# Second attention, half 0 beside the experts: masks and exponentials of a batch split over two expert steps

## The chip, the cores and the metric

The kernel runs on all 8 cores of one Trainium2 chip. Every core takes one of the eight sequences of the input (256 tokens of 128 channels) and computes it alone; nothing is exchanged. The metric is the device time of the slowest core in microseconds. The kernel before takes 234.88 us (median of 3 runs, 234.87 to 235.14).

## The reference, cut to what matters

Two layers stand behind each other, each an attention and a mixture of experts around a residual stream `x`. The change lies where the experts of layer 0 and the attention of layer 1 overlap.

```python
# layer 0, experts: 8 experts of 352 hidden columns, all computed for all tokens, weighted by the router
h = silu(xe @ w1[e]) * (xe @ w3[e]);  out = out + h @ w2[e]
x = x + gb * out
# layer 1, attention: 16 heads of 8 channels, 4 groups of keys and values
h = layernorm(x) * (1 + ca) + sa
Xr = rope(h);  Q, K, V = Xr @ W_q.T, Xr @ W_k.T, Xr @ W_v.T
scores = Q @ K.T / sqrt(8) + mask          # mask: -1e9 above the diagonal
attn = softmax(scores);  out = (attn @ V) @ W_o.T
x = x + ga * out
```

## The kernel before

The 256 tokens are worked on as two halves of 128 (h = 0 and 1). Every engine has a list of instructions written out by hand; an engine works its own list in order and waits at an instruction until semaphores reach a count. No scheduler moves anything.

**The experts of layer 0** (class `Experts0`) run in NU = 12 steps for each half, u = 0 to 11. In step u TensorE makes four products into a PSUM bank (`pe_up`, L821), ScalarE takes a tanh of them (`act_tanh`, L830), VectorE makes the gated product from it in two instructions (`dve_gate`, L838 and L842), and two steps later TensorE multiplies that by the second weights (`pe_down`, L853, DOWN = 2 steps behind). There are three banks for the first products (UPS = 3), so `pe_up` of step u needs the gate of step u - 3. When the gate of step 11 is done, TensorE makes the last `pe_down`, VectorE adds the result to x (`dve_x`, L860), and the layer norm ahead of the attention of half 1 begins with a product of the new x (`pe_mean`, L164).

**The attention of layer 1, half 0** runs in the gaps of the steps of half 1. Its 16 heads form four batches of four heads of 128 keys. For a batch n: `pe_scores` (L1005) at step A1_SCORES[n] = 5, 7, 8, 10; `dve_mask` (L1018, L1019) adds the mask on VectorE and takes the minimum of each row, one instruction with an accumulator read for each head; `act_exps` (L1029) makes four exponentials on ScalarE; `pe_turn` (L1044) transposes them; `act_turned` (L1051) copies the transposes to SBUF. The masks of batches 0, 1 and 2 follow the gate of steps 5, 7 and 8 on VectorE, that of batch 3 follows the last gate. The exponentials of batches 0, 1 and 2 follow the tanh of steps 6, 8 and 10 (A1_EXPS), those of batch 3 follow all of the steps. The transposes of batches 0 and 1 are at steps 8 and 10, and the copies of them on ScalarE too, behind the exponentials of that step.

**The semaphores at the change.** `dve_mask` counts `masked_done` up by one behind its last head, and `act_exps` waits for `masked_done` to reach n + 1 ahead of its first exponential. `act_exps` counts `exp_done` up behind its last head, and `pe_turn` waits for that. `dve_mask` of batch n waits for `exp_done` of batch n - 2 (two buffers), `pe_scores` of batch n for `masked_done` of batch n - 2 (two PSUM banks). The semaphores carry whole batches.

Lines of helpers are shared by both halves and all steps, so a step is found in the trace by its time. Step 8, for example, is the third from last with 96 rows instead of 128.

Of the kernel before, what the change touches and what calls it, by code (L numbers as in the profile page):

```python
# [93 lines left out]
def since(eng, sem, value):  # L94
    if value > 0:
        eng.wait_ge(sem, value)
# [202 lines left out]
class Attention0:  # L299
# [346 lines left out]
    def act_exps(self, act, g):  # L646
        if g in self.SHIFTS_DVE:
            act.wait_ge(self.shift_dve, self.SHIFTS_DVE.index(g) + 1)
        else:
            act.wait_ge(self.shift_pool, self.SHIFTS_POOL.index(g) + 1)  # L650
        act.activation(self.group(g), self.group(g), ACT.Exp).then_inc(self.exp_done, 1)
# [211 lines left out]
class Attention1:  # L863
# [142 lines left out]
                           start=True, stop=True)  # L1006
        mm.then_inc(self.s_done, 1)

    def dve_mask(self, dve, h, n):

        at, keys = self.count(h, n), self.KEYS[h]
        mask = self.mask[:, P:2 * P] if h == 0 else self.mask[:, 0:L]
        dve.wait_ge(self.s_done, at + 1)
        since(dve, self.exp_done, at + 1 - self.MASKED)
        for j, p, r, c in self.heads(h, n):
            cols = slice(keys * j, keys * j + keys)
            if j == 0:
                dve.memset(self.wait_cell[:, h, p:p + 1], 0.0)  # L1018
            op = dve.tensor_tensor_reduce(self.masked[:, at % self.MASKED, cols], self.s_ps[at % 2][:, cols], mask,  # L1019
                                          -D1 ** -0.5, -3.0 * NEG, ALU.add, ALU.min, self.low[:, h, p:p + 1])  # L1020
        op.then_inc(self.masked_done, 1)

    def act_exps(self, act, h, n):
        at, keys = self.count(h, n), self.KEYS[h]
        act.wait_ge(self.masked_done, at + 1)
        since(act, self.turn_done, at + 1 - self.SLOTS)
        for j, p, r, c in self.heads(h, n):
            cols = slice(keys * j, keys * j + keys)
            op = act.activation(self.probs[:, at % self.SLOTS, cols], self.masked[:, at % self.MASKED, cols], ACT.Exp, scale=-1.0,  # L1029
                                bias=self.low[:, h, p:p + 1])  # L1030
        op.then_inc(self.exp_done, 1)

    def turn_place(self, h, n):

# [423 lines left out]
def build(nc, k):  # L1458
# [20 lines left out]
    setup, a0, e0, a1, e1 = Setup(k), Attention0(k, norms), Experts0(k, norms), Attention1(k, norms), Experts1(k)  # L1479
# [3 lines left out]
    def hx(h):  # L1483
        return k.h[:, tokens(h)]
# [12 lines left out]
    A1_SCORES, A1_EXPS = (5, 7, 8, 10), (6, 8, 10)  # L1497

    @block.sync
    def _(sp):  # L1500
        sp.dma_start(k.x, d["x"]).then_inc(k.x_loaded, 16)
        setup.load(sp, 0)
        for g in range(QUADS):
            sp.dma_start(a0.w_qk[:, g], d["w_qk"][:, g]).then_inc(a0.qk_loaded[g], 16)
        sp.dma_start(a0.mlp_w, d["mlp_w"]).then_inc(a0.mlp_loaded, 16)
        a0.sp_windows(sp, 0)
        a0.sp_windows(sp, 1)
        a0.sp_windows(sp, 2)
        sp.dma_start(a0.w_v, d["w_v"]).then_inc(a0.v_loaded, 16)
        sp.dma_start(e0.gate_w, d["gate_w"]).then_inc(e0.small_loaded, 16)  # L1510
        sp.dma_start(e0.w_last, d["e0_last"]).then_inc(e0.small_loaded, 16)
        sp.wait_ge(setup.done, len(setup.PARTS))
        sp.wait_ge(a0.tabs, 2)
        for i in range(E0 // 2):
            sp.dma_start(e0.w[:, 2 * i:2 * i + 2], d["e0_w"][:, 2 * i:2 * i + 2]).then_inc(e0.w_loaded[i], 16)

        sp.wait_ge(a0.v_done, 2 * HALVES)
        sp.dma_start(a0.w_o, d["w_o0"]).then_inc(a0.o_loaded, 16)
        sp.dma_start(a1.flat, d["a1_w"]).then_inc(a1.w_loaded, 16)
        sp.dma_start(e1.pars, d["pars"]).then_inc(e1.pars_loaded, 16)  # L1520

        sp.wait_ge(a0.proj_done, HALVES * QUADS)
        sp.wait_ge(a0.hid_done, len(STEPS))
        for l in range(LY):
            sp.dma_start(e1.w[:, l], d["e1_w"][:, l]).then_inc(e1.w_loaded[l], 16)
        sp.wait_ge(e0.down_done, HALVES * NU)
        sp.dma_start(e1.b2, d["b2_rows"]).then_inc(e1.b2_loaded, 16)
        for h in range(HALVES):
            sp.wait_ge(e1.x_done, h + 1)
            sp.dma_start(k.out[tokens(h), :], e1.x[:, h, :]).then_inc(e1.stored, 16)  # L1530
        sp.wait_ge(e1.stored, 16 * HALVES)
# [50 lines left out]
    @block.scalar  # L1582
    def _(act):
        act.dma_start(cols.a, d["cols"]).then_inc(k.cols_loaded, 16)
        setup.act_first(act)
        act.dma_start(a0.rope[:, 0], d["rope0"][:, 0]).then_inc(a0.rope_loaded0, 16)
        act.dma_start(a0.rope[:, 1], d["rope0"][:, 1]).then_inc(a0.rope_loaded1, 16)
        setup.act(act)
        a0.act_distances(act)
        a0.act_softplus(act)  # L1590
        a0.act_tables(act)
        setup.load(act, 1)
        setup.load(act, 2)
        setup.act_table(act, ACT.Gelu)
        for g in range(QUADS):
            a0.act_scores(act, 0, g)
        a0.act_ta(act, 0)
        for n in range(STEPS_LOW):
            if n + 1 < STEPS_LOW:
                a0.act_ta(act, n + 1)  # L1600
            a0.act_gelu(act, n)
        for g in range(QUADS):
            a0.act_scores(act, 1, g)
        a0.act_ta(act, STEPS_LOW)
        for n in range(STEPS_LOW, len(STEPS)):
            at = n - STEPS_LOW
            if n + 1 < len(STEPS):
                a0.act_ta(act, n + 1)
            if at == BREAK + 1:
                setup.act_table(act, ACT.Gelu)  # L1610
            a0.act_gelu(act, n)
            if at == BREAK:
                for g in range(GROUPS // 2 + 1):
                    a0.act_exps(act, g)
            if at in (BREAK + 2, BREAK + 3):
                a0.act_turned(act, 2 * (at - BREAK - 2))

        for u in range(NU):
            for g in range(GROUPS // 2):
                if TAIL_EXPS[g] == u:  # L1620
                    a0.act_exps(act, GROUPS // 2 + g)
            e0.act_tanh(act, 0, u)
            for g in range(GROUPS // 2):
                if TAIL_EVEN[g] == u:
                    a0.act_turned(act, GROUPS // 2 + 2 * g)
        for u in range(NU):
            if u == A1_SCORES[0]:
                a1.act_round(act, 0)
            e0.act_tanh(act, 1, u)
            if u in A1_EXPS:  # L1630
                a1.act_exps(act, 0, A1_EXPS.index(u))
            if u - 3 in A1_SCORES[:2]:
                a1.act_turned(act, 0, A1_SCORES.index(u - 3))
        a1.act_exps(act, 0, a1.NB[0] - 1)
        a1.act_turned(act, 0, a1.NB[0] - 2)
        e1.act_rows(act)
        a1.act_turned(act, 0, a1.NB[0] - 1)
        a1.act_round(act, 1)
        a1.act_unscaled(act, 0, 0)
        for n in range(a1.NB[1] + 1):  # L1640
            if n < a1.NB[1]:
                a1.act_exps(act, 1, n)
            if n == 1:
                a1.act_o(act, 0)
            if n == a1.NB[1]:
                setup.act_table(act, ACT.Gelu)
            if n >= 2:
                a1.act_turned(act, 1, n - 2)
        e1.act_gelu(act, 0)
        a1.act_o(act, 1)  # L1650
        for g in range(1, NG):
            e1.act_gelu(act, g)

    @block.vector
    def _(dve):
# [125 lines left out]
        for u in range(NU):  # L1781
            if u == A1_SCORES[0]:
                a1.dve_split(dve, 0)
            e0.dve_gate(dve, 1, u)
            if u == 0:
                norms[0].dve_eps(dve, AT_A1)
            if u == 2:
                norms[0].dve_scale(dve, AT_A1, hx(0))
                norms[0].dve_modulate(dve, AT_A1, hx(0), 1, 0)
            if u == 3:  # L1790
                a1.dve_rotate(dve, 0)
            if u in A1_SCORES[:-1]:
                a1.dve_mask(dve, 0, A1_SCORES.index(u))
        a1.dve_mask(dve, 0, a1.NB[0] - 1)
        e0.dve_x(dve, 1)
        norms[1].dve_center(dve, AT_A1, x(1), hx(1))
# [392 lines left out]
```

## Time and profile before

| | us |
|---|---|
| median of 3 runs | 234.88 |
| the profiled execution, its own time | 234.21 |
| its span on the slowest core (core 6) | 232.3 |
| spans of the 8 cores | 230.9 to 232.3 |
| experts of layer 0, half 1, steps 6 to 11 with the last add to x (core 6) | 126.6 to 140.1 |
| busy over the span: TensorE, VectorE, ScalarE, GpSimd | 214.4, 157.7, 110.0, 66.9 |

Times of rows are microseconds from the start of the span; mean durations are marked ns. PE is TensorE's matmul, PEld its weight load, which runs ahead beside the matmuls; DVE is VectorE, ACT ScalarE. A row of the timeline has start, duration, engine, line, operation, and in brackets the idle time of the engine ahead of it with what ended it. "x4" merges instructions of one kind in a row. Tile names are those of the memory's first use: the tanh is `rope_parts<-bank`, the gate's second part `qk<-rope_parts,bank`, the masked scores and the exponentials both `logits_probs`, the copied transposes `qk<-bank`.

### The profile page before, as it was taken

The page shows a single profiled execution, that of the slowest core. Times are in us where ns is not written, and L with a number is a line of the kernel's source. Part 1 is how long each engine was busy: PE and PEld are TensorE (multiplying, and loading weights), DVE is VectorE, ACT ScalarE, POOL GpSimd, SP SyncE. Part 2 cuts the span into 40 slices and gives each one's busy share as a digit, 9 for nine tenths or more (in the row PEclk, how much of TensorE's full clock was granted, in tenths as well). Part 3 has the DMA queues.
Part 4 walks back from the last instruction along what each step waited for, and adds up shares of the span by engine and source line. Part 5 has one row for each costly group of instructions (what it writes and reads, how often), then busy time and mean ns, then how long its engine had stood idle before and what let it go on. Part 6 is the DMA issues. An engine that isn't in the chain of part 4 may idle for free.

```text
span 232.3 us, 5229 instructions; the slowest of 8 cores (230.9 to 232.3 us)
## 1 busy us (share of the span) xinstructions
PE 214.4 (92%) x1857; PEld 186.9 (80%) x1857; DVE 157.7 (68%) x619; ACT 110.0 (47%) x289; POOL 66.9 (29%) x109
## 2 busy tenths in 40 slices
PE   8998988899898996899999999999968999999994
PEld 7977955664695674899989987777868999999994
DVE  2378477467855689837888754486668778777774
ACT  5523223348723483201223644579453555566662
POOL 4678242001520513200310000013315234532540
PEclk9999999999999999999999999999999999999999
DMA  6759999600700059999000005000000000000000
GB/s 175 171 160 203 198 263 360 236 0 4 253 0 1 0 169 291 302 330 358 3 4 0 0 3 181 1 4 0 3 0 0 4 0 0 4 0 4 0 14 11
DMA packets 8361, 21.56 MB, mean 93 GB/s; under 512 B 1712, under 2 KB 6064, under 8 KB 7696
## 3 DMA queue, kind: packets, MB, share of 16 engines
q1 hardware_dynamic: 7616, 20.31, 29.6%
q10 hardware_dynamic: 720, 0.92, 1.4%
q8 instruction: 15, 0.25, 0.4%
q14 instruction: 10, 0.08, 0.1%
HBM read 18.21 MB, written 0.13 MB: 79 GB/s over the span
## 4 chain that ended last, share of the span: by engine, by line
PE 77%; DVE 12%; ACT 5%; issue 3%; POOL 2%; DVEq 0%; ACTq 0%
PE bank L1314 12%; PE bank L1340 12%; PE bank L821 8%; PE bank L592 7%; PE bank L138 4%; PE bank L608 4%; PE bank L853 4%; PE bank L454 3%; PE bank L499 3%; PE bank L727 2%; PE bank L564 2%; PE bank L1005 2%; PE bank L1077 2%; PE bank L741 2%; PE bank L131 1%
## 5 line engine op out<-in xcount | busy, mean ns | idle before, releaser
L1324 ACT ACTIVATE scores<-bank,pars 128x128 f32<-128x128 f32 x128 | 36.3, 370 | 26.0 <-PE bank L1314 26.0
L1340 PE MATMUL bank<-e_w,scores 128*128 128x128 f32 x256 | 33.9, 276 | 2.6 <-DVE scores L1368 2.2
L1314 PE MATMUL bank<-scores,e_w 128*128 128x128 f32 x256 | 34.3, 278 | 0.0
L1340 PEld LDWEIGHTS bank<-e_w,scores 128*128 128x128 f32 x256 | 31.1, 192 | 3.1 <-issue 2.6
L1314 PEld LDWEIGHTS bank<-scores,e_w 128*128 128x128 f32 x256 | 31.1, 192 | 0.2 <-issue 0.2
L821 PE MATMUL bank<-qk,e_w 128*128 128x128 f32 (+1 forms) x192 | 26.0, 278 | 0.0
L821 PEld LDWEIGHTS bank<-qk,e_w 128*128 128x128 f32 (+1 forms) x192 | 22.9, 182 | 0.7 <-issue 0.3
L592 PE MATMUL bank<-e_w,mlp_w 128*128 128x256 f32 (+4 forms) x88 | 20.7, 357 | 2.9 <-DVE e_w L579 1.5
L830 ACT ACTIVATE rope_parts<-bank 128x256 f32<-128x256 f32 (+1 forms) x24 | 9.1, 380 | 28.9 <-PE bank L821 24.2
L574 ACT ACTIVATE e_w<-bank 64x256 f32<-64x256 f32 (+4 forms) x22 | 7.4, 337 | 28.2 <-PE bank L564 28.2
L592 PEld LDWEIGHTS bank<-e_w,mlp_w 128*128 128x128 f32 x88 | 14.1, 189 | 8.0 <-ACT e_w L574 5.4
L186 POOL TENSOR_TENSOR rstd<-var_plus_eps,neg_half 128x1 f32<-128x1 f32 x6 | 3.3, 549 | 47.8 <-DVE var_plus_eps L182 47.8
L1268 POOL TENSOR_SCALAR scores<-scores,pars 128x128 f32<-128x128 f32 x24 | 10.7, 451 | 17.9 <-DVE scores L1275 17.9
L662 POOL TENSOR_TENSOR logits_probs<-logits_probs,inv_row_sum 128x256 f32<-128x256 f32 (+5 forms) x8 | 7.9, 993 | 26.7 <-DVE inv_row_sum L669 26.7
L579 DVE COPY e_w<-bank 64x256 f32<-64x256 f32 (+4 forms) x22 | 8.3, 379 | 10.0 <-PE bank L564 9.7
L1368 DVE SCALAR_TENSOR_TENSOR scores<-bank,r_comb,scores 128x128 f32<-128x128 f32 x30 | 10.4, 347 | 5.9 <-PE bank L1340 5.5
L1029 ACT ACTIVATE logits_probs<-logits_probs 128x128 f32<-128x128 f32 (+1 forms) x32 | 12.3, 445 | 4.2 <-DVE logits_probs L1019 4.1
L600 ACT ACTIVATE hidden<-bank,cols 128x512 f32<-128x512 f32 (+4 forms) x22 | 13.1, 594 | 1.4 <-PE bank L592 1.4
L608 PE MATMUL bank<-hidden,mlp_w 128*64 128x256 f32 (+4 forms) x88 | 12.7, 366 | 0.8 <-ACT hidden L600 0.8
L138 PE MATMUL bank<-spare 128*128 128x128 f32 x66 | 12.4, 336 | 1.0 <-DVE spare L1656 1.0
L838 DVE SCALAR_TENSOR_TENSOR rope_parts<-rope_parts,bank 128x256 f32<-128x256 f32 (+1 forms) x24 | 9.9, 414 | 4.9 <-ACT rope_parts L830 4.9
L467 DVE TENSOR_TENSOR e_w<-bank,rope 128x1024 f32<-128x1024 f32 x8 | 9.8, 1223 | 4.9 <-PE bank L454 4.7
(183 smaller groups left out, 429.3 us busy)
## 6 DMA issues: line engine op xcount, KB each, us to landing
e_w<-in_e_w SPq DMA_DIRECT2D x4, 2048.0 KB, 20.3
e_w<-in_e_w SPq DMA_DIRECT2D x4, 960.0 KB, 11.9
e_w<-kerple_shifted SPq DMA_DIRECT2D x2, 1024.0 KB, 12.9
e_w<-in_w_qk SPq DMA_DIRECT2D x4, 256.0 KB, 5.9
e_w<-in_b_rows SPq DMA_DIRECT2D x1, 1024.0 KB, 4.9
a_w<-in_a_w SPq DMA_DIRECT2D x1, 849.0 KB, 6.1
e_w<-kerple_shifted SPq DMA_DIRECT2D x2, 256.0 KB, 4.7
w_v_o<-in_w_v SPq DMA_DIRECT2D x1, 512.0 KB, 15.6
```

The source lines that it names most:

```text
L138: pe.matmul((k.spare_ps if bank is None else bank)[:, 0:P], k.spare, k.spare, start=True, stop=True)
L592: mm = pe.matmul(side_by_side(self.hid_ps[n % 2][:, a * w:a * w + w], STEPS[n]), weights, step_columns(values, STEPS[n]), start=True, stop ...
L600: act.activation(self.hid[:, n % 2, 0:2 * w], self.hid_ps[n % 2][:, 0:2 * w], ACT.Gelu, bias=self.cols[:, 3:4])\
L608: mm = pe.matmul(self.step_ps(n)[64 * half:64 * half + 64, 0:w], self.w2, self.hid[:, n % 2, half * w:half * w + w], start=False, stop=Tru ...
L821: mm = pe.matmul(self.up_place(h, u)[:, j, a, :], self.w[:, e, c0:c0 + n], self.xe[:, e, :], start=True, stop=True)
L838: dve.scalar_tensor_tensor(self.linear[0:n, at % 2], self.tanh[0:n, at % 2], 1.0, a[:, :, 0, :], ALU.add, ALU.mult)\
L1029: op = act.activation(self.probs[:, at % self.SLOTS, cols], self.masked[:, at % self.MASKED, cols], ACT.Exp, scale=-1.0, bias=self.low[:, ...
L1268: return eng.tensor_scalar(self.xe[:, g % self.XS, :], src, self.par(l, e), self.par(l, E1 + e), ALU.mult, ALU.add)
L1314: mm = pe.matmul(self.h_ps[g % self.UPS][:, P * fc:P * fc + P], self.w[:, i // HALVES, e, P * fc:P * fc + P], self.xe[:, g % self.XS, :], ...
L1324: op = act.activation(self.hid[:, g % self.HS, fc, :], self.h_ps[g % self.UPS][:, P * fc:P * fc + P], ACT.Gelu, bias=self.par(i // HALVES, ...
L1340: mm = pe.matmul(self.y_ps[g % 2][:, 0:P], self.hid[:, g % self.HS, fc, :], self.w[:, i // HALVES, e, F1 + P * fc:F1 + P * fc + P], start= ...
L1368: dve.scalar_tensor_tensor(dst, y, comb, self.acc, ALU.mult, ALU.add).then_inc(self.tw_done, 1)
```

## The change

Masks and exponentials of a batch are each written in two parts of two heads. `dve_mask` and `act_exps` get a list of heads; only the part with the last head counts the semaphore up. The masks of batches 0 and 1 now follow the gates of steps 5, 6 and 7, 8; the masks of batch 2 follow those of steps 9 and 10 (the whole batch stood at step 8). The exponentials of batches 0, 1 and 2 follow the tanh of steps 6 and 7, 8 and 9, 10 and 11. Batch 3 stays whole. TensorE's list does not change, nor does any other.

```diff
-    def dve_mask(self, dve, h, n):
+    def dve_mask(self, dve, h, n, heads=(0, 1, 2, 3)):
...
         for j, p, r, c in self.heads(h, n):
+            if j not in heads:
+                continue
             cols = slice(keys * j, keys * j + keys)
-            if j == 0:
+            if j == heads[0]:
                 dve.memset(self.wait_cell[:, h, p:p + 1], 0.0)
...
-        op.then_inc(self.masked_done, 1)
-
-    def act_exps(self, act, h, n):
+        if heads[-1] >= self.BATCH[h] - 1:
+            op.then_inc(self.masked_done, 1)
+
+    def act_exps(self, act, h, n, heads=(0, 1, 2, 3)):
         at, keys = self.count(h, n), self.KEYS[h]
         act.wait_ge(self.masked_done, at + 1)
...
-        op.then_inc(self.exp_done, 1)
+        if heads[-1] >= self.BATCH[h] - 1:
+            op.then_inc(self.exp_done, 1)
...
             e0.act_tanh(act, 1, u)
             if u in A1_EXPS:
-                a1.act_exps(act, 0, A1_EXPS.index(u))
+                a1.act_exps(act, 0, A1_EXPS.index(u), (0, 1))
+            if u - 1 in A1_EXPS:
+                a1.act_exps(act, 0, A1_EXPS.index(u - 1), (2, 3))
             if u - 3 in A1_SCORES[:2]:
                 a1.act_turned(act, 0, A1_SCORES.index(u - 3))
...
-            if u in A1_SCORES[:-1]:
-                a1.dve_mask(dve, 0, A1_SCORES.index(u))
+            if u in A1_SCORES[:2]:
+                a1.dve_mask(dve, 0, A1_SCORES.index(u), (0, 1))
+            if u - 1 in A1_SCORES[:2]:
+                a1.dve_mask(dve, 0, A1_SCORES.index(u - 1), (2, 3))
+            if u - 1 == A1_SCORES[2]:
+                a1.dve_mask(dve, 0, 2, (0, 1))
+            if u - 2 == A1_SCORES[2]:
+                a1.dve_mask(dve, 0, 2, (2, 3))
```

ScalarE before, from the tanh of step 8 to the exponentials of batch 3. L830 is a tanh, L1029 an exponential, L1051 the copy of a batch of transposes:

```order
L830 ACTIVATE rope_parts<-bank 96x256
L1029 ACTIVATE logits_probs<-logits_probs 128x128 x4
L1051 ACTIVATE qk<-bank 128x512
L830 ACTIVATE rope_parts<-bank 128x256 x2
L1029 ACTIVATE logits_probs<-logits_probs 128x128 x4
L1051 ACTIVATE qk<-bank 128x512
L830 ACTIVATE rope_parts<-bank 96x256
L1029 ACTIVATE logits_probs<-logits_probs 128x128 x4
```

ScalarE after, the same stretch, where L1034 is the exponential and L1057 the copy:

```order
L830 ACTIVATE rope_parts<-bank 96x256
L1034 ACTIVATE logits_probs<-logits_probs 128x128 x2
L1057 ACTIVATE qk<-bank 128x512
L830 ACTIVATE rope_parts<-bank 128x256
L1034 ACTIVATE logits_probs<-logits_probs 128x128 x2
L830 ACTIVATE rope_parts<-bank 128x256
L1034 ACTIVATE logits_probs<-logits_probs 128x128 x2
L1057 ACTIVATE qk<-bank 128x512
L830 ACTIVATE rope_parts<-bank 96x256
L1034 ACTIVATE logits_probs<-logits_probs 128x128 x6
```

Two exponentials of batch 1 have moved from between the tanh of step 8 and that of step 9 to behind the tanh of step 9, and two of batch 2 from ahead of the tanh of step 11 to behind it. The copies keep their places.

VectorE before, from the gate of step 9 to the first mask of batch 3. L838 and L842 are a gate, L1018 and L1019 the mask:

```order
L838 SCALAR_TENSOR_TENSOR rope_parts<-rope_parts,bank 128x256
L842 SCALAR_TENSOR_TENSOR qk<-rope_parts,bank 128x256
L838 SCALAR_TENSOR_TENSOR rope_parts<-rope_parts,bank 128x256
L842 SCALAR_TENSOR_TENSOR qk<-rope_parts,bank 128x256
L838 SCALAR_TENSOR_TENSOR rope_parts<-rope_parts,bank 96x256
L842 SCALAR_TENSOR_TENSOR qk<-rope_parts,bank 96x256
L1018 MEMSET logits_probs 128x1
L1019 ISA logits_probs<-bank,a_w 128x128
```

VectorE after, from the gate of step 10 to the first mask of batch 3, with L1020 and L1021 as the mask:

```order
L838 SCALAR_TENSOR_TENSOR rope_parts<-rope_parts,bank 128x256
L842 SCALAR_TENSOR_TENSOR qk<-rope_parts,bank 128x256
L1020 MEMSET logits_probs 128x1
L1021 ISA logits_probs<-bank,a_w 128x128
L1021 ISA logits_probs 128x1
L1021 ISA logits_probs<-bank,a_w 128x128
L1021 ISA logits_probs 128x1
L838 SCALAR_TENSOR_TENSOR rope_parts<-rope_parts,bank 96x256
L842 SCALAR_TENSOR_TENSOR qk<-rope_parts,bank 96x256
L1020 MEMSET logits_probs 128x1
```

The second two masks of batch 2 now stand between the gates of steps 10 and 11; the first two stand in the same way between those of steps 9 and 10. Before, no mask stood between the gates of steps 9, 10 and 11.

## Rows read from the trace of the kernel before

**Rows 1.** The page, busy time by engine over the whole span.

```profile
PE 214.4 (92%) x1857; PEld 186.9 (80%) x1857; DVE 157.7 (68%) x619; ACT 110.0 (47%) x289; POOL 66.9 (29%) x109
```

**Rows 2.** One stretch, core 6: length, busy by engine, granted clock, DMA share, GB/s.

```profile
126.00:141.00 15.00, 14.08 (x116) 12.79 (x116) 9.94 (x52) 7.88 (x25) 0.00 (x0) 1.00 0.03 5
```

**Rows 3.** Timeline of TensorE, core 6: the two transposes and the last waits.

```profile
131.39 0.47 PEld L1044 LDWEIGHTS bank<-cols,logits_probs 128*128 128x128 f32 x4
...
135.29 0.47 PEld L1044 LDWEIGHTS bank<-cols,logits_probs 128*128 128x128 f32 x4
...
139.00 0.71 PE L853 MATMUL bank<-qk,e_w_last 96*128 96x128 f32 x4 [0.48 <-DVE qk L842]
140.16 0.49 PE L164 MATMUL bank<-x,mean_mat 128*128 128x128 f32 x2 [0.44 <-DVE x L860]
```

**Rows 4.** Timeline of ScalarE, core 6.

```profile
127.83 0.38 ACT L830 ACTIVATE rope_parts<-bank 128x256 f32<-128x256 f32 x1 [1.74 <-PE bank L821]
128.11 1.26 ACT L1029 ACTIVATE logits_probs<-logits_probs 128x128 f32<-128x128 f32 x4
129.28 0.36 ACT L830 ACTIVATE rope_parts<-bank 128x256 f32<-128x256 f32 x1
131.25 0.38 ACT L830 ACTIVATE rope_parts<-bank 96x256 f32<-96x256 f32 x1 [1.61 <-PE bank L821]
...
133.81 0.38 ACT L830 ACTIVATE rope_parts<-bank 128x256 f32<-128x256 f32 x1 [0.53 <-PE bank L821]
135.15 0.38 ACT L830 ACTIVATE rope_parts<-bank 128x256 f32<-128x256 f32 x1 [0.96 <-PE bank L821]
...
137.67 0.38 ACT L830 ACTIVATE rope_parts<-bank 96x256 f32<-96x256 f32 x1 [0.49 <-PE bank L821]
139.83 1.28 ACT L1029 ACTIVATE logits_probs<-logits_probs 128x128 f32<-128x128 f32 x4 [1.79 <-DVE logits_probs L1019]
142.99 0.60 ACT L1051 ACTIVATE qk<-bank 128x512 f32<-128x512 f32 x1 [1.88 <-PE bank L1044]
143.48 0.48 ACT L1219 ACTIVATE scores<-bank 128x384 f32<-128x384 f32 x1
```

**Rows 5.** Timeline of VectorE, core 6: gates, a batch of masks, the last add.

```profile
128.25 0.42 DVE L838 SCALAR_TENSOR_TENSOR rope_parts<-rope_parts,bank 128x256 f32<-128x256 f32 x1 [0.40 <-ACT rope_parts L830]
128.70 0.42 DVE L842 SCALAR_TENSOR_TENSOR qk<-rope_parts,bank 128x256 f32<-128x256 f32 x1
...
130.48 0.28 DVE L1019 CUSTOM_DVE_ANT_0 logits_probs<-bank,a_w 128x128 f32<-128x128 f32 x1
...
130.90 0.08 DVE L1019 DVE_READ_ACCUMULATOR2_ANT logits_probs<- 128x1 f32 x1
...
138.53 0.42 DVE L842 SCALAR_TENSOR_TENSOR qk<-rope_parts,bank 96x256 f32<-96x256 f32 x1
138.88 0.28 DVE L1019 CUSTOM_DVE_ANT_0 logits_probs<-bank,a_w 128x128 f32<-128x128 f32 x1
...
139.72 0.08 DVE L1019 DVE_READ_ACCUMULATOR2_ANT logits_probs<- 128x1 f32 x1
139.75 0.35 DVE L860 SCALAR_TENSOR_TENSOR x<-bank,mod,x 128x128 f32<-128x128 f32 x1
```

**Rows 6.** Spans of two cores and their mean granted clock.

```profile
core 4: 232.3 us, clock 0.985
...
core 6: 232.3 us, clock 0.998
```

**Rows 7.** Timeline of ScalarE, core 4: the exponentials of batch 3.

```profile
137.38 1.28 ACT L1029 ACTIVATE logits_probs<-logits_probs 128x128 f32<-128x128 f32 x4 [1.79 <-DVE logits_probs L1019]
```

**Rows 8.** Timeline of TensorE, core 4, behind its longest late wait.

```profile
171.16 1.13 PE L1340 MATMUL bank<-e_w,scores 128*128 128x128 f32 x8 [1.83 <-DVE scores L1368]
```

**Rows 9.** One microsecond of core 4, columns as in rows 2.

```profile
173.00:174.00 1.00, 1.00 (x5) 1.00 (x6) 0.90 (x5) 0.00 (x0) 0.47 (x1) 0.50 0.00 0
```

**Rows 10.** The stretch with the same wait on core 6, columns as in rows 2.

```profile
172.00:176.00 4.00, 1.99 (x16) 1.81 (x17) 3.27 (x14) 0.10 (x1) 0.82 (x2) 1.00 0.00 0
```

More of the change, by code:

```diff
@@ L1027, in act_exps @@
         for j, p, r, c in self.heads(h, n):
+            if j not in heads:
+                continue
             cols = slice(keys * j, keys * j + keys)
```

## The prediction

> **What bounds the kernel now.** I read the page first: TensorE is busy for 92% of the span [rows 1], so work of other engines costs something only where TensorE waits for it. Then the stretch that the change touches: from 126 to 141 us TensorE is busy for 14.08 of 15.00 us, VectorE for 9.94, ScalarE for 7.88, at full clock [rows 2]. VectorE and ScalarE have some 5 and 7 us of slack there, and the reader is to see that the slack is not where it matters. TensorE's two waits lie at the end of the stretch: 0.48 us for the gate of step 11, then 0.44 us for the new x [rows 3]. Up to there the order of TensorE's own list sets the pace, and both waits hang on one line of work: first products of step 11, tanh of step 11 (starts 137.67), gate 11 (second part starts 138.53), last second product (139.00) beside the masks of batch 3 (138.88 to 139.80), add to x (139.75), product for the norm of half 1 (140.16) [rows 3 to 5]. What makes the tanh of step 11 late makes all of the rest late: half 1 of the attention and the second experts start from that x, and the three lists are in order.
>
> So the question is whether the tanh of step 11 still starts at 137.67, when its products are ready. Before, ScalarE had been idle for 0.49 us ahead of it [rows 4]: that is the margin on ScalarE.
>
> **The prices.** All from core 6.
> - A tanh that waits for its products starts at 127.83, 131.25, 133.81, 135.15 and 137.67 (steps 6, 8, 9, 10, 11) [rows 4]. TensorE's list is unchanged, so these stay the earliest starts. That of step 7 may start at about 129.2: it stands at 129.28 right behind four exponentials, and I take 129.28 as its earliest start.
> - Next instruction behind a tanh on ScalarE: 128.11 - 127.83 = 0.28. One exponential: (129.28 - 128.11) / 4 = 0.29; the pair ends 0.29 + 0.39 = 0.68 behind its start (the last of four ends at 128.11 + 1.26 = 129.37, that is 0.38 or 0.39 behind its own start). Copy of transposes to the next: 143.48 - 142.99 = 0.49 [rows 4].
> - Tanh start to gate start: 128.25 - 127.83 = 0.42. First to second part of a gate 0.45. Second part to the first mask behind it: 138.88 - 138.53 = 0.35 [rows 4, 5]. So gate start to mask start is 0.80.
> - A pair of masks: first mask 130.48, second read of the accumulator 130.90 to 130.98, so 0.50 from start to done; the next instruction starts 0.03 behind the start of a read (139.72 to 139.75), so a pair holds VectorE for 0.45 [rows 5]. The small memset at its head lies inside the 0.35 above.
> - Last mask done to exponential: 139.80 to 139.83, 0.03 [rows 4, 5].
>
> **What the change adds: a wait at the first half.** The semaphore counts whole batches. The first two exponentials still wait until all four masks are done, and the last two masks now stand behind the gate of the next step. In steps 6, 8 and 10 that is the gate which needs the tanh just issued. So each first pair of exponentials stops ScalarE for tanh to gate to masks, and behind it in the queue stand the copy of transposes and the next tanh. I follow it step by step.
>
> Batch 0. Tanh 6 at 127.83, gate 6 at 128.25, masks at 128.25 + 0.80 = 129.05, done 129.55. Exponentials at 129.58 (before 128.11). Tanh 7 at 129.58 + 2 x 0.29 = 130.16 instead of 129.28. The second pair at 130.44 is done at 131.12; the transposes of batch 0 load at 131.39 [rows 3]: in time, with 0.27 to spare. Gate 7 at 130.58, masks of batch 1 (first pair) from 131.38, VectorE free at 131.83. The second products of step 7 come two steps later, at about 133.5, so nothing on TensorE sees this.
>
> Batch 1. Tanh 8 at 131.25, on time. Its gate would start at 131.67 but VectorE is free at 131.83: gate 8 at 131.83, masks at 132.63, done 133.13. Exponentials at 133.16 instead of 131.53. Copy of transposes at 133.74, tanh 9 at 134.23 instead of 133.81. Second pair at 134.51, done 135.19; the transposes of batch 1 load at 135.29 [rows 3], 0.10 to spare.
>
> Batch 2. Gate 9 at 134.65, first masks of batch 2 at 135.45, VectorE free at 135.90. Tanh 10 at 135.15, on time (ScalarE free at 135.09). Its gate wants 135.57 and gets 135.90. Masks at 136.70, done 137.20. Exponentials at 137.23, copy of transposes at 137.81, tanh 11 at 138.30 instead of 137.67.
>
> So gate 11, the last second product, the masks of batch 3 and the add to x are each 138.30 - 137.67 = **0.63 us** late. The two exponentials of batch 2 behind tanh 11 start at 138.58 and end at 139.26, under the gate and the masks, and hide. The exponentials of batch 3 start at 139.83 + 0.63, with ScalarE free. The transposes of batches 2 and 3 come over 2 us behind the add to x, as before: hidden. In all VectorE has 3 memsets more, of some 0.06 us each, inside the gaps already priced. No DMA, no GpSimd instruction and nothing of TensorE's list is moved.
>
> **What it removes.** One thing: tanh 7 stood directly behind four exponentials, and masks of batch 1 and 2 stood in one piece. None of these held TensorE up: between 126 and 141 us the view of the waits has only the two for it that stand in [rows 3], so what gets earlier there gives nothing back. I count it as 0.
>
> The bounds of the sum. Were nothing carried over from one step to the next (gate 10 at 135.57), the masks of batch 2 would be done at 136.87 and tanh 11 would start at 137.97: +0.30. The upper bound within this mechanism: if either transpose missed its exponentials, TensorE would slip by what is missing, up to half a pair (0.29 each), but the end hangs on tanh 11, so most of that hides behind the 0.63; with 0.1 us for each of the three stalls on a wait, in place of 0.03, it is +0.63 + 3 x 0.07 + 0.2 = about +1.0. I take 0.63, as each term is a row.
>
> The profiled execution took 234.21 us, 0.67 below the median of the runs. The sum against itself is 234.21 + 0.63 = 234.84; on the median, 234.88 + 0.63 = 235.51. **Forecast 235.5 us.**
>
> **Two rules weighed.** The rows show TensorE as the fullest engine by far [rows 1]. The Trainium skill (Perfetto Trace Analysis, "Identifying the Most-Contended Engine") says to find the engine with the highest occupancy and work on that one; by that rule a reshuffle on two engines that are 68% and 47% busy would come out as no change, 234.9. The trace agrees with it for the whole and not for the last step, where TensorE's two waits are for VectorE [rows 3].
>
> Of waiting, the rows show that the exponentials of batch 3 start 0.03 us behind the last mask and nothing passes them [rows 4]. The Trainium skill (TensorE: Matmul & The Clock Gate, "Architectural detail: the array is 16x 32x32, not 1x 128x128") says that ScalarE and VectorE take their queues strictly first in, first out. Were it otherwise, the tanh could pass the blocked pair and the sum would be 0; with it, it is the one above.
>
> **The rivals.**
>
> *Hidden, no difference.* The fullest engine hides all, or the gates come quicker than I read. For it: 5 us of slack on VectorE, and the margin of 0.49 us ahead of tanh 11. Against it: to hide, exponentials, copy and the wait (2 x 0.29 + 0.49 + 0.03 = 1.10) must end by 137.67, so the masks of batch 2 must be done by 136.57; even the lower bound has 136.87. A result under +0.47 us, which I could not tell from none, needs about 0.16 us less than my sum. Time 234.9 to 235.3.
>
> *Faster: ScalarE and VectorE smoother.* The split keeps any one block on them short. If TensorE's step pace, and not only its end, hung on a gate or tanh that stood behind a block of four, the steps would shorten. The one such row is tanh 7 at 129.28, late by about 0.1 us [rows 4]; were that all on the path, the time would be 234.8, and three of such blocks would give 234.6. It decides only if TensorE waits for gate 7 or 8, and the trace has no such wait.
>
> *Worse: the clock.* TensorE's wait at 138.5 grows from 0.48 to 1.11 us, with another 0.44 behind. Core 4 waited 1.83 us at 169 to 171 [rows 8], and its granted clock then fell to 0.50, 1.2 GHz in place of 2.4 [rows 9]; core 6 had the same wait and stayed at 1.00 [rows 10]. Core 4 was 139.83 - 137.38 = 2.45 us ahead of core 6 at the exponentials of batch 3 [rows 4, 7] and level at the end [rows 6]: that is the price of such a fall. One at 139 us on the core that ends last would give 235.5 + 2.4 = 237.9. The Trainium skill (the clock page again, "Part 1: The HAM clock gate") says that the half clock follows too little activity and that the moment varies from run to run; the trace agrees, one of these two cores fell behind the same wait and the other did not.
>
> **How the numbers follow.** A time within 0.2% of before, 0.47 us, is what a measurement cannot tell from none. The forecast's mechanism has 72%: of it some four parts in five lie above +0.47 us (0.58) and the rest below (0.14). No difference, 15%. Faster, 6%. The clock, 7%. Slower is 0.58 + 0.07 = 0.65, same 0.14 + 0.15 = 0.29, faster 0.06. The range goes from the hidden case, 234.9, to 236.2: the upper bound of +1.0 and 0.3 for how the half clock at 172 us falls on the last core. What lies outside is most of the clock case and of the faster case.
>
> **What would show it.** In the profile after: the first exponentials of batches 0, 1 and 2 at about 129.6, 133.2 and 137.2 on core 6's scale, each behind a wait for a mask; tanh 7, 9 and 11 late by 0.9, 0.4 and 0.6; gate 10 late by 0.3; TensorE's wait for the last gate at 1.1 us in place of 0.48; all behind it shifted by one amount. Wrong would be: a tanh 11 at the end of its products, a wait of TensorE at a transpose, or a shift at 140 us that the later stages give back.

## The result and the profile after

| | before | after |
|---|---|---|
| median, 21 executions each, us | 235.19 | 236.76 |
| ratio after to before, 95% interval | | 1.0048 (1.0026 to 1.0070) |
| profiled execution, us | 234.21 | 238.57 |
| spans of the 8 cores in it | 230.9 to 232.3 | 230.8 to 236.7 |

The change makes the kernel slower, by 1.1 us by the ratio and by 1.57 us by the medians. The medians are over all executions, while the ratio leaves out those marked as disturbed: the 257.18 us before, and six of the changed kernel, from 236.68 to 241.81 us, the profiled one among them. So the ratio may be rather too low for the changed kernel; run again beside others, it came to 1.0072. Forecast were 235.5 us, that is +0.63, and a range up to 236.2. The direction was right, the size was not, and 236.76 lies outside of the range. Some 0.3 us of that is the kernel before, whose 21 executions have 235.19 where the three that the forecast started from had 234.88.

In the stage of the change the forecast holds. Of the changed kernel I show core 3, whose clock was full there; it stands 0.97 us ahead of core 6 of the kernel before at tanh 6 (126.86 against 127.83, [rows 4]). The timeline of ScalarE:

```profile
126.86 0.38 ACT L830 ACTIVATE rope_parts<-bank 128x256 f32<-128x256 f32 x1 [1.74 <-PE bank L821]
128.62 0.69 ACT L1034 ACTIVATE logits_probs<-logits_probs 128x128 f32<-128x128 f32 x2 [1.38 <-DVE logits_probs L1021]
129.22 0.36 ACT L830 ACTIVATE rope_parts<-bank 128x256 f32<-128x256 f32 x1
...
132.16 0.69 ACT L1034 ACTIVATE logits_probs<-logits_probs 128x128 f32<-128x128 f32 x2 [1.51 <-DVE logits_probs L1021]
132.76 0.57 ACT L1057 ACTIVATE qk<-bank 128x512 f32<-128x512 f32 x1
133.24 0.37 ACT L830 ACTIVATE rope_parts<-bank 128x256 f32<-128x256 f32 x1
...
136.21 0.69 ACT L1034 ACTIVATE logits_probs<-logits_probs 128x128 f32<-128x128 f32 x2 [1.65 <-DVE logits_probs L1021]
136.81 0.58 ACT L1057 ACTIVATE qk<-bank 128x512 f32<-128x512 f32 x1
137.28 0.37 ACT L830 ACTIVATE rope_parts<-bank 96x256 f32<-96x256 f32 x1
```

Three exponentials (L1034), each the first of its batch, stand behind a wait for the masks (L1021), where before there was none [rows 4]. Measured from tanh 6, the tanh of steps 7, 9 and 11 start at 2.36, 6.38 and 10.42 us; before they started at 1.45, 5.98 and 9.84. That is 0.91, 0.40 and 0.58 later; forecast were 0.88, 0.42 and 0.63. TensorE and VectorE at the end of the steps, the same core:

```profile
138.60 0.71 PE L853 MATMUL bank<-qk,e_w_last 96*128 96x128 f32 x4 [1.06 <-DVE qk L842]
139.76 0.49 PE L164 MATMUL bank<-x,mean_mat 128*128 128x128 f32 x2 [0.44 <-DVE x L860]
...
133.65 0.42 DVE L838 SCALAR_TENSOR_TENSOR rope_parts<-rope_parts,bank 128x256 f32<-128x256 f32 x1 [1.51 <-ACT rope_parts L830]
...
134.87 0.42 DVE L838 SCALAR_TENSOR_TENSOR rope_parts<-rope_parts,bank 128x256 f32<-128x256 f32 x1
...
139.35 0.35 DVE L860 SCALAR_TENSOR_TENSOR x<-bank,mod,x 128x128 f32<-128x128 f32 x1
```

The wait for the last gate is 1.06 us in place of 0.48 [rows 3], the second wait is unchanged, and the add to x starts 12.49 us behind tanh 6 in place of 11.92, on each of the 8 cores within 0.02. Gate 10 (134.87) starts with no idle time ahead of it, right behind the first masks of batch 2: that is the knock-on from step to step that the prediction counted.

What the forecast missed lies right behind. The slowest core of the changed kernel is core 6. Its stretches from 139 us on, with the columns of [rows 2]:

```profile
139.00:140.00 1.00, 0.56 (x5) 0.37 (x5) 0.82 (x7) 0.45 (x2) 0.00 (x0) 1.00 0.00 0
140.00:141.00 1.00, 1.00 (x10) 0.83 (x12) 0.57 (x2) 0.83 (x3) 0.00 (x0) 0.72 0.43 66
141.00:142.00 1.00, 1.00 (x12) 0.58 (x8) 0.01 (x1) 0.00 (x0) 0.00 (x0) 0.50 0.70 197
...
146.00:147.00 1.00, 1.00 (x7) 1.00 (x5) 0.61 (x2) 0.00 (x0) 0.00 (x0) 0.50 0.00 0
147.00:148.00 1.00, 1.00 (x9) 0.60 (x9) 0.26 (x1) 0.00 (x0) 0.00 (x0) 0.87 0.00 0
```

The granted clock goes from 1.00 to 0.50, 1.2 GHz in place of 2.4, right behind the two waits and stays there until 147. Four of the 8 cores show this (0, 5, 6 and 7); in the profile before, none has it between 130 and 150 us. Its price can be read from the way from the add to x to the first product of the second experts: 23.41 us on the four cores at full clock, as before, 24.85 and 24.87 on cores 0 and 7, 26.27 and 26.46 on cores 5 and 6, whose half clock lasts twice as long. So a short fall costs 1.45 us and a long one 2.9 to 3.05. The changed kernel run again, whose profiled execution took 237.06 us, shows the same: 24.87 and 24.97 on two cores, 26.34 and 26.48 on two, 23.41 on the other four.

Core 6 fell a second time, to 0.50 from 178 to 181 us. From the add to x to the end of the span every core without a fall takes 92.5 to 92.7 us, in this profile and in the one before; core 6 takes 97.2, its first fall and some 1.6 us for the second.

### The profile page after: what moved, and what is told of

Same layout as the page of the kernel before. It is cut to its first block, busy times and chain, and to the rows that moved or that the text cites. A ratio compares the mean times of both kernels' runs of the same rounds, so it can differ in the third digit from the quotient of the medians.

```text
span 236.7 us, 5233 instructions; the slowest of 8 cores (230.8 to 236.7 us)
## 1 busy us (share of the span) xinstructions
PE 217.0 (92%) x1857; PEld 188.7 (80%) x1857; DVE 157.7 (67%) x622; ACT 110.1 (47%) x289; POOL 67.0 (28%) x109
## 4 chain that ended last, share of the span: by engine, by line
PE 74%; DVE 13%; ACT 5%; issue 4%; POOL 2%; DMA 1%; DVEq 0%; ACTq 0%
PE bank L1346 12%; PE bank L1320 12%; PE bank L821 7%; PE bank L592 7%; PE bank L608 4%; PE bank L853 3%; PE bank L138 3%; PE bank L454 3%; PE bank L499 3%; PE bank L727 2%; PE bank L564 2%; PE bank L1083 2%; PE bank L741 2%; PE bank L1005 1%; PE bank L131 1%
## 5 line engine op out<-in xcount | busy, mean ns | idle before, releaser
L1346 PE MATMUL bank<-e_w,scores 128*128 128x128 f32 x256 | 34.8, 281 | 2.6 <-DVE scores L1374 2.2
L1320 PE MATMUL bank<-scores,e_w 128*128 128x128 f32 x256 | 34.9, 281 | 0.0
L1346 PEld LDWEIGHTS bank<-e_w,scores 128*128 128x128 f32 x256 | 31.9, 196 | 3.1 <-issue 2.6
L1320 PEld LDWEIGHTS bank<-scores,e_w 128*128 128x128 f32 x256 | 31.7, 195 | 0.2 <-issue 0.2
L830 ACT ACTIVATE rope_parts<-bank 128x256 f32<-128x256 f32 (+1 forms) x24 | 9.1, 378 | 25.4 <-PE bank L821 20.6
L1034 ACT ACTIVATE logits_probs<-logits_probs 128x128 f32<-128x128 f32 (+1 forms) x32 | 12.6, 446 | 8.1 <-DVE logits_probs L1021 8.1
L138 PE MATMUL bank<-spare 128*128 128x128 f32 x66 | 13.1, 353 | 1.0 <-DVE spare L1664 1.0
L838 DVE SCALAR_TENSOR_TENSOR rope_parts<-rope_parts,bank 128x256 f32<-128x256 f32 (+1 forms) x24 | 9.9, 414 | 5.9 <-ACT rope_parts L830 5.9
```

What stands on the lines that cost most here:

```text
L138: pe.matmul((k.spare_ps if bank is None else bank)[:, 0:P], k.spare, k.spare, start=True, stop=True)
L838: dve.scalar_tensor_tensor(self.linear[0:n, at % 2], self.tanh[0:n, at % 2], 1.0, a[:, :, 0, :], ALU.add, ALU.mult)\
L1320: mm = pe.matmul(self.h_ps[g % self.UPS][:, P * fc:P * fc + P], self.w[:, i // HALVES, e, P * fc:P * fc + P], self.xe[:, g % self.XS, :], ...
L1346: mm = pe.matmul(self.y_ps[g % 2][:, 0:P], self.hid[:, g % self.HS, fc, :], self.w[:, i // HALVES, e, F1 + P * fc:F1 + P * fc + P], start= ...
```

## The experiments

Theory A: the semaphore for whole batches makes ScalarE stop; only the last stop reaches TensorE, 0.58 us late on every core; the longer wait of TensorE is then followed on some cores by half clock, which is the rest. A stop is ScalarE idle for masks with work queued behind it. The rivals were that splitting costs by itself, that every stop costs its part, and that half clock there comes at random.

The ratio goes by the slowest of 8 cores and is noisy. I therefore read each experiment in three more ways: the stage (add to x behind tanh 6, to 0.01 us), the number of cores whose clock fell behind it in the one profile, and the mean span over all cores of all compared executions, against the executions of before on the same chip. The standard error of that difference is 0.1 to 0.15 us, and 0.25 for the masks alone, of which there are four executions.

| kernel | add to x, behind tanh 6 | TensorE's wait for gate 11 | cores with half clock behind it | mean span, difference | ratio (95%) |
|---|---|---|---|---|---|
| before | 11.92 | 0.48 | 0 of 8 | | |
| semaphore for pairs | 11.92 | 0.48 | 0 of 8 | 0.00 | 1.0002 (0.9977 to 1.0026) |
| third batch's masks back | 11.92 | 0.48 | 0 of 8 | +0.29 | 1.0018 (0.9994 to 1.0042) |
| exponentials split only | 11.92 | 0.48 | 0 of 8 | -0.18 | 0.9986 (0.9958 to 1.0013) |
| masks split only | 14.23 | 2.54 | 6 of 8 | +4.68 | 1.0208 (1.0144 to 1.0271) |
| before, tanh 11 late by 0.20 | 12.11 | 0.67 | 0 of 8 | +0.23 | 1.0009 (0.9982 to 1.0035) |
| before, tanh 11 late by 0.57 | 12.48 | 1.04 | 4 of 8 | +0.93 | 1.0075 (1.0043 to 1.0107) |
| changed kernel again | 12.49 | 1.05 | 4 of 8 | +0.92 | 1.0072 (1.0039 to 1.0105) |
| changed, 4 fillers in the wait | 12.50 | 0.16 | 0 of 8 | +0.42 | 1.0035 (1.0012 to 1.0057) |
| changed, 8 fillers | 12.97 | none | 0 of 8 | +0.97 | 1.0055 (1.0029 to 1.0081) |
| before, fillers at 169 us | 11.92 | 0.48 | 0 of 8 | -0.54 | 0.9991 (0.9969 to 1.0013) |

For the masks split only, 14.23 is a core at full clock.

**A semaphore for each pair.** On the changed kernel:

```diff
-        act.wait_ge(self.masked_done, at + 1)
+        if heads[-1] >= self.BATCH[h] - 1:
+            act.wait_ge(self.masked_done, at + 1)
+        else:
+            act.wait_ge(self.pair_masked, at + 1)   # dve_mask counts it up behind its first pair
```

> The changed kernel, but the first pair of masks of a batch counts a semaphore of its own and the first pair of exponentials waits for that alone. Theory A (the wait for the whole batch stops ScalarE, and the last such stop makes the tanh of step 11 late): tanh 11 starts again 9.84 us behind tanh 6 as before (changed kernel 10.43), TensorE waits 0.48 us for the last gate, not 1.07, and the time is that of before, ratio 0.999 to 1.002, with no half clock behind 139 us on most cores. Theory B (the splitting itself costs, through more instructions and the masks moved between the gates of steps 9 and 10): tanh 11 stays 0.3 to 0.6 us late and the ratio stays at 1.002 to 1.005.

ScalarE of core 6, whose tanh 6 starts at 127.67:

```profile
129.01 0.38 ACT L830 ACTIVATE rope_parts<-bank 128x256 f32<-128x256 f32 x1 [0.38 <-PE bank L821]
...
133.64 0.38 ACT L830 ACTIVATE rope_parts<-bank 128x256 f32<-128x256 f32 x1 [1.08 <-PE bank L821]
...
135.40 0.69 ACT L1040 ACTIVATE logits_probs<-logits_probs 128x128 f32<-128x128 f32 x2
136.00 0.58 ACT L1063 ACTIVATE qk<-bank 128x512 f32<-128x512 f32 x1
137.50 0.38 ACT L830 ACTIVATE rope_parts<-bank 96x256 f32<-96x256 f32 x1 [0.92 <-PE bank L821]
```

The pair follows tanh 10 at once, and tanh 11 starts 9.83 us behind tanh 6 again, released by TensorE after 0.92 us of idleness. The order of the changed kernel, kept whole, costs nothing once the semaphore carries what the instruction needs. It gains nothing either: tanh 7 is 0.11 us earlier than before, and nobody waited for it.

**The masks of batch 2 whole at step 8 again.**

```diff
-            if u - 1 == A1_SCORES[2]:
-                a1.dve_mask(dve, 0, 2, (0, 1))
-            if u - 2 == A1_SCORES[2]:
-                a1.dve_mask(dve, 0, 2, (2, 3))
+            if u == A1_SCORES[2]:
+                a1.dve_mask(dve, 0, 2)
```

> The changed kernel with the masks of batch 2 whole at step 8 again; exponentials still in pairs, semaphores for whole batches. Theory A: only the last of the three stops reaches TensorE. Tanh 7 stays about 0.9 us late and tanh 9 about 0.4 us late, but tanh 11 is on time and the ratio is 0.999 to 1.002. Rival (each of the stops costs its part): with two of three stops left, TensorE is still late by 0.3 us or more at the last add and the ratio is 1.002 or more.

Tanh 7 and 9 stay late (2.36 and 6.38), tanh 11 is on time at 9.83, and so is the add to x. So only the last stop reached TensorE. The mean span is 0.29 us longer all the same, and the place is elsewhere: from the add to x to the second experts this kernel takes 23.66 us in place of 23.41 on all cores. Its VectorE has there, in half 1 (core 2):

```profile
152.65 0.06 DVE L1020 MEMSET logits_probs<- 128x1 f32 x1
152.86 0.42 DVE L1021 CUSTOM_DVE_ANT_0 logits_probs<-bank,a_w 128x256 f32<-128x256 f32 x1 [0.16 <-issue]
```

In the changed kernel the same mask starts with its memset, without a gap (152.46 and 152.48, core 2). The gap ends at "issue", no engine is named, and the instructions there are the same; the list ahead of them is one instruction shorter (one memset). Why the gap is there was not settled.

**Only the exponentials, only the masks.** Each half of the change alone. Only the exponentials:

```diff
-            if u in A1_SCORES[:2]:
-                a1.dve_mask(dve, 0, A1_SCORES.index(u), (0, 1))
...
+            if u in A1_SCORES[:-1]:
+                a1.dve_mask(dve, 0, A1_SCORES.index(u))
```

> Only the exponentials in pairs (tanh 6 and 7, 8 and 9, 10 and 11), the masks whole at steps 5, 7 and 8 as before. Theory A: the masks are done before the first pair asks for them, so ScalarE never stops for them; tanh 7 starts 1.34 us behind tanh 6, tanh 9 and 11 are on time, the last add is on time, no half clock at 139 us, ratio 0.998 to 1.002. Rival (splitting the exponentials costs by itself): tanh 11 late, ratio 1.002 or more.

Only the masks:

```diff
-                a1.act_exps(act, 0, A1_EXPS.index(u), (0, 1))
-            if u - 1 in A1_EXPS:
-                a1.act_exps(act, 0, A1_EXPS.index(u - 1), (2, 3))
+                a1.act_exps(act, 0, A1_EXPS.index(u))
```

> Only the masks in pairs and moved as in the change, the exponentials of a batch whole behind tanh 6, 8 and 10. Theory A, worked out with the prices of the prediction: tanh 7 at 129.58 + 1.17 = 130.75 (1.5 us late), gate 8 at 132.42, tanh 9 at 135.41 (1.6 us late), gate 10 at 137.08, masks of batch 2 done 138.38, tanh 11 at 138.41 + 1.17 + 0.49 = 140.07, 2.4 us late; TensorE waits 2.5 to 2.9 us for the last gate, and half clock follows on most cores; mean span +3 to +4.5 us, ratio 1.012 to 1.02. So with the masks in this order the pairs of exponentials save 1.8 us against whole batches. Rival (each stop costs only what it did in the changed kernel): last add 0.6 to 1.2 us late, ratio 1.005 to 1.008.

With the exponentials alone, every tanh is on time and the ratio holds 1. With the masks alone, core 3 (tanh 6 at 127.66, full clock here):

```profile
138.19 1.28 ACT L1034 ACTIVATE logits_probs<-logits_probs 128x128 f32<-128x128 f32 x4 [2.32 <-DVE logits_probs L1021]
139.37 0.57 ACT L1057 ACTIVATE qk<-bank 128x512 f32<-128x512 f32 x1
139.85 0.36 ACT L830 ACTIVATE rope_parts<-bank 96x256 f32<-96x256 f32 x1
...
141.17 0.71 PE L853 MATMUL bank<-qk,e_w_last 96*128 96x128 f32 x4 [2.55 <-DVE qk L842]
```

Tanh 11 starts 139.85 - 127.66 = 12.19 behind tanh 6, 2.35 us late where the prices of the prediction gave 2.4. So the masks' new places, with the semaphore for whole batches, do the harm, and the pairs of exponentials take 1.8 of the 2.35 us back. The mean span, expected at +3 to +4.5, rose by 4.7, and the ratio of 1.0208 is a little above the 1.012 to 1.02 expected. Half clock lasted longer here, some 10 us on five of the cores.

**The late tanh alone.** Exponentials that nobody uses, ahead of tanh 11 in the kernel before:

```diff
+            if u == NU - 1:
+                for i in range(4):
+                    act.activation(a1.unscaled[:, P * i:P * i + P], k.ident, ACT.Exp, bias=setup.first_call[:, 0:1])
             e0.act_tanh(act, 1, u)
```

The first form had no `bias`:

> The kernel before, with four exponentials more on ScalarE ahead of the tanh of step 11 (their result is used by nobody), so that it starts at 137.09 + 4 x 0.29 = 138.25 in place of 137.67, 0.58 us late, and nothing else differs. Theory A: this alone repeats the change: 0.58 us at the last add, TensorE's wait 1.07 us, half clock behind 139 us on some cores, ratio 1.004 to 1.006. Rival (the change costs something else beside the late tanh): ratio 1.0025 or less, all of it the shift, and no more half clock at 139 us than before.

I mis-sized it: without the bias from SBUF they took 0.20 us each, and tanh 11 was 0.20 late in place of 0.58. Nothing of the expectation for 0.58 could be tested, but it gave a point between: a wait of 0.67 us, no half clock, mean span +0.23. The second form:

> The kernel before with four exponentials more ahead of tanh 11, now with a bias from SBUF as the real ones have, so that they take 0.29 us each (without it they took 0.20 and the tanh was 0.20 late, mean span +0.23 us). Tanh 11 starts 10.43 us behind tanh 6, as in the changed kernel. Theory A (the late tanh is all of the change): last add 0.58 us late, TensorE's wait 1.05 us, and everything behind it as in the changed kernel beside it, half clock at 139 us on some cores too, ratio within 0.1% of its. Rival (the change acts by something else too): the changed kernel is slower than this one by more than 0.2%.

ScalarE and TensorE of core 0:

```profile
135.03 1.27 ACT L1631 ACTIVATE logits_probs<-cols,first_call 128x128 f32<-128x128 f32 x4
136.20 0.37 ACT L830 ACTIVATE rope_parts<-bank 96x256 f32<-96x256 f32 x1
...
137.52 0.71 PE L853 MATMUL bank<-qk,e_w_last 96*128 96x128 f32 x4 [1.04 <-DVE qk L842]
```

The same core's stretch behind it, columns as in [rows 2]:

```profile
139.00:143.00 4.00, 4.00 (x31) 3.22 (x31) 0.74 (x3) 0.64 (x3) 0.18 (x1) 0.59 0.82 260
```

Now the kernel before, with all its masks and exponentials where they were, does what the changed one does: add to x at 12.48, half clock behind it on 4 of 8 cores, mean span +0.93 against +0.92, ratio 1.0075 against 1.0072. So, as far as these differences can tell (0.2 us between the two mean spans), the late tanh 11 is the whole of the change.

**The changed kernel again**, on the chip of three of the others:

> The changed kernel as it is, on one chip with the three beside it and the kernel before, so that the span of every core of every run can be compared. Theory A: each core's add to x(1) is 0.58 us late; the mean span over all cores and runs rises by 0.58 plus about 0.2 us of half clock behind 139 us (seen on 1 to 4 of 8 cores), and the slowest core by 1.0 to 1.5 us (ratio 1.004 to 1.006), because the half clock falls on some core of nearly every run. Rival (the first ratio of 1.0048 was chance, the change costs the 0.58 us alone): mean span +0.5 to +0.65 us, ratio 1.002 to 1.003, no core with half clock at 139 us.

Half clock behind 139 us on 4 of 8 cores again (0, 1, 3 and 5), and a mean span 0.92 us longer, where 0.78 was expected. One of them, core 3:

```profile
139.00:143.00 4.00, 4.00 (x31) 3.29 (x30) 0.74 (x3) 0.57 (x2) 0.25 (x1) 0.59 0.73 262
```

The rival named a ratio of 1.002 to 1.003 and no core with half clock, and both are excluded; its mean span of 0.5 to 0.65 is less clearly so. The ratio is above the 1.004 to 1.006 that I expected, but the intervals of the two ratios of this kernel, 1.0048 and 1.0072, overlap.

**Fillers in the wait.** Products of a zero tile, whose result nobody reads, while TensorE waits for gate 11:

```diff
         e0.pe_down(pe, 1, NU - 2)
+        keep_warm(pe, k, 4, b[2])
         e0.pe_down(pe, 1, NU - 1)
```

First with 8 in place of 4:

> The changed kernel with 8 filler products of TensorE (0.11 us each, about 0.9 us) ahead of the last second product, inside its wait of 1.07 us. Theory A (of the 1.1 us that the change costs by the ratio, 0.58 is the late tanh 11 and the rest is that TensorE's longer wait is more often followed by the half clock at 139 to 148 us): the last add stays 0.58 us late, half clock at 139 us is seen on 0 or 1 of 8 cores (changed kernel 4 of 8), and the ratio falls from 1.0048 to about 1.0025. Rival (the half clock comes at random or by the two waits that both kernels have): 3 or more of 8 cores fall again and the ratio stays near 1.005.

The length was wrong: each call runs as two products, so 8 of them took 1.78 us, longer than the wait, the add to x came 1.05 us late, and the ratio was 1.0055 in place of 1.0025. But no core fell at 139 us. With 4:

> The changed kernel with 4 fillers (each runs as two products, 0.22 us; 0.89 us in all) in TensorE's wait of 1.05 us; the 8 fillers of the earlier run took 1.78 us and made the last add 1.05 us late in place of 0.58. Theory A: last add 0.58 us late as in the changed kernel, no core with half clock at 139 to 148 us, mean span +0.55 to +0.65 us, ratio 1.002 to 1.003. Rival (half clock there does not follow from this wait): cores with half clock at 139 us as in the changed kernel beside it, ratio as its.

TensorE of core 6:

```profile
138.21 1.06 PE L138 MATMUL bank<-spare 128*128 128x128 f32 x8
139.43 0.71 PE L853 MATMUL bank<-qk,e_w_last 96*128 96x128 f32 x4 [0.16 <-DVE qk L842]
```

Its clock behind them, columns as in [rows 2]:

```profile
140.00:144.00 4.00, 3.56 (x37) 2.97 (x36) 1.27 (x8) 1.86 (x6) 0.55 (x1) 1.00 0.47 164
```

Gate and add to x are as late as in the changed kernel (12.50), TensorE sits idle for 0.16 in place of 1.05 us, and no core falls: from the add to x to the second experts it is 23.41 us on all 8. The mean span is +0.42, half of the changed kernel's +0.92 on the same chip; 0.55 to 0.65 was expected, within the uncertainty of the mean, and the ratio of 1.0035 is just above the 1.002 to 1.003 expected. So the two parts of the loss are taken apart. The shift of 0.58 us stays with the fillers in. Half clock goes, and it is worth some 0.3 us (0.92 less 0.58) to 0.5 us (0.92 less 0.42) in the mean of the cores.

One thing does not add up. The four falls of a profile come to 1.10, 1.13 and 0.75 us in the mean of its 8 cores (changed, changed again, tanh late by 0.57), more than 0.3 to 0.5. A part is given back: behind the wait at 169 us only 3 of these 24 cores fell, against 13 of 40 in the five profiles with tanh 11 at most 0.20 late and no filler, and a fall there costs 1.6 us or more. The rest may be the chance of three profiles; it was not settled.

**Fillers in the kernel before.** The same in its longest late wait, 1.83 us at 169 to 171 us [rows 8], where 5 of its cores fell:

```diff
         e1.pe_down(pe, 1)
+        keep_warm(pe, k, 7, b[0][:, 2 * P:3 * P])
         e1.pe_down(pe, 2)
```

> The kernel before with 7 fillers (1.55 us) in TensorE's wait of 1.83 us at 169 to 171 us, behind which 5 of 8 cores of its profile had half clock for 3.4 us or more. If the half clock follows from a wait that TensorE spends idle, no core has it at 172 to 180 us, the late stage does not move, and the slowest core gains: mean span 0.3 to 0.8 us shorter, ratio 0.996 to 0.999. Rival (fillers do not count as work, or the cores with half clock are not the late ones): the ratio is 0.999 to 1.001.

No core has half clock at 172 to 180 us, and the mean span is 0.54 us shorter, as expected. The slowest core does not gain measurably: 0.9991, interval 0.9969 to 1.0013, which is what the rival named. The clock thus follows the idle wait of TensorE here too, but what the filled wait saves is mostly on cores that are not the last to end. In the profile before core 6, which came latest into the late stages and stayed at full clock there, ended level with core 4, which came early and fell [rows 6, 10]. So this is no version that beats the kernel before, by what can be measured.

## Why the prediction was wrong, point by point

- **Where the time hangs** was right: the tanh of step 11, through the last gate. The three kernels with tanh 11 on time (pairs of semaphores, third batch back, exponentials only) have the add to x on time, and the kernel before with a late tanh repeats the loss.
- **The walk through the steps** was right to 0.05 us: +0.91, +0.40 and +0.58 for tanh 7, 9 and 11 against 0.88, 0.42 and 0.63. The 0.63 is 0.05 too large, because gates 9 and 10 started 6.79 and 8.01 us behind tanh 6, where my sum had 6.82 and 8.07. That both transposes are in time held too: tanh 10, which follows TensorE's order, is at 7.32 behind tanh 6 in both kernels.
- **What the change removes: nothing**, right. With the pair's own semaphore the same order gives 1.0002.
- **First in, first out.** It holds here, as 2.35 us of late tanh with whole batches show: the tanh did not pass the blocked exponentials.
- **The failed step is the clock.** I had it as a rival, with mechanism and place, and gave it 7% and a price of 2.4 us "on the core that ends last", beside a main case in which the clock stays and the sum has nothing for it. Two errors. It is not one event for the program but one for each core: four of 8 cores had it in each of three profiles with a wait of 1.04 to 1.07 us. With 8 cores, some core that pays is often the last to end; 15 of the 21 executions took more than 236 us, against 5 of 21 before. The trace before could have told me: 5 of its 8 cores fell behind the wait at 169 us, and I had looked at two. And it cannot stand beside the shift as an alternative: the shift makes the wait longer and so brings it along. The term for it in the sum should have been some 0.3 to 0.5 us in the mean of the cores and more on the slowest, and the range should have reached to 237. The single price lay between the two that were measured, 1.45 us for a short fall and 2.9 to 3.05 for a long one; the 2.4 us had come from a long one in a later stage. The sign that all behind the wait would be shifted by one amount failed for the same reason.
- **The most-contended engine.** The Trainium skill (Perfetto Trace Analysis, "Identifying the Most-Contended Engine") says to optimize the engine with the highest occupancy first, and to judge TensorE by its share of peak work and by how long its weight loads are busy. The weight loads are busy for 80% here, still the highest [rows 1]. The prediction weighed, and did not take, the reading that a reshuffle on the two less busy engines is then free. The runs decide against that reading for this place: +0.93 us of mean span from four idle exponentials on an engine that is busy for 47% of the span.
- **The clock's page.** The Trainium skill (TensorE: Matmul & The Clock Gate, "Part 1: The HAM clock gate") says that the array is slow by default and that activity lifts it. The fillers agree: with products whose result nobody reads put into the wait, 0 of 8 cores fell in place of 4 of 8. For the moment varying from run to run the prediction had only two cores of one execution; two profiles of the changed kernel show it, with cores 0, 5, 6 and 7 in one and 0, 1, 3 and 5 in the other.

## What to carry to other kernels

When work is split to fit between other steps, split its semaphore as well: an instruction list in order turns a wait for the second half into a stop of everything queued behind the first half. And where the change lengthens a wait of TensorE, price the clock for each core and take the slowest: with several cores it is no small chance but a term of the sum. A few products whose result nobody reads, put into the wait, took that part back here.

## What the runs showed of the hardware that I had not expected

- TensorE's wait of 0.48 or 0.67 us (with 0.44 behind it) was followed by half clock on 0 of 48 cores in six profiles (before, semaphore for pairs, third batch back, exponentials only, 0.20 late, fillers at 169 us), one of 1.04 to 1.07 on 12 of 24, one of 2.54 on 6 of 8.
- An exponential with a bias read from SBUF took 0.29 us to the next one, the same tile without it 0.20 us.
- In one kernel, whose VectorE list was one instruction shorter than the changed kernel's, VectorE had a gap of 0.16 us at "issue" some 14 us behind the add to x, and all 8 cores reached the second experts 0.25 us later. That the length of the list is the cause is not shown; the kernel before, with a list shorter still, has no such gap.
